# The sample convolution in chunks of two tiles, with two sample buffers, cut in two pieces around a turn

**Profiler page.** The page is one execution under the profiler, slowest core; times in us unless marked ns, Lnnn a source line. Parts: engine busy times, 40 slices in busy tenths (PEclk is TensorE's granted clock), DMA queues, the critical chain, the costliest instruction groups (busy, mean ns, idle before and its releaser), DMA issues. The chain is left out here.

```text
span 11335.4 us, 186162 instructions
## 1 busy us (share of the span) xinstructions
PE 8587.8 (76%) x45952; PEld 5143.0 (45%) x45952; DVE 7426.5 (66%) x17383; ACT 4400.9 (39%) x9710; POOL 5279.4 (47%) x6770
## 2 busy tenths in 40 slices
PE   8888888888888888875666667666666766666774
PEld 4544444555555444442344444444444444444331
DVE  7666666776776666655666666666666666665565
ACT  5555555555555555542222222222222222222345
POOL 2222222222222222226777777777777777774000
PEclk9999999999999999986777778777777787777876
DMA  0000000000000000007677666767766776764205
GB/s 15 13 13 13 13 13 13 13 13 7 8 13 13 13 13 13 7 27 223 197 218 215 209 210 208 214 205 216 216 209 205 212 214 201 214 207 124 97 0 181
DMA packets 374890, 1254.21 MB, mean 111 GB/s; under 512 B 70424, under 2 KB 71960, under 8 KB 359448
## 3 DMA queue, kind: packets, MB, share of 16 engines
q0 software_dynamic: 285696, 950.77, 28.8%
q1 hardware_dynamic: 85640, 265.63, 6.2%
q10 hardware_dynamic: 2448, 25.69, 0.6%
HBM read 1055.68 MB, written 186.12 MB: 110 GB/s over the span
## 5 line engine op out<-in xcount | busy, mean ns | idle before, releaser
L268 POOL DMA_INDIRECT sa_got<-scratch_table,sa_idx x3600 | 4076.6, 1132 | 1275.0 <-issue 1106.7
L902 POOL COPY at_kvsel<-at_kv 128x128 f32 x3136 | 1174.7, 375 | 3757.3 <-issue 3361.4
L335 DVE SCALAR_TENSOR_TENSOR sa_got<-sa_got,sa_frac 128x256 f32<-128x256 f32 (+1 forms) x3600 | 1527.8, 478 | 879.4 <-DMA sa_got<-scratch_table,sa_idx 803.7
L503 PE MATMUL sa_p_turn<-sa_ident,sa_smp 128*128 128x128 f32 (+1 forms) x3600 | 777.5, 341 | 1500.1 <-DVE sa_smp L340 1475.9
L646 ACT ACTIVATE sa_samp<-sa_p_turn 128x384 f32<-128x384 f32 (+1 forms) x1200 | 572.1, 485 | 1994.0 <-PE sa_p_turn L503 1991.9
L503 PEld LDWEIGHTS sa_p_turn<-sa_ident,sa_smp 128*128 128x128 f32 (+1 forms) x3600 | 503.5, 174 | 1782.9 <-issue 1779.2
L1210 DVE SCALAR_TENSOR_TENSOR at_oimg<-at_vpad,at_taps,at_oimg (+1 forms) x1584 | 1093.5, 690 | 114.2 <-DVE at_oimg L1198 67.6
L340 DVE SCALAR_TENSOR_TENSOR sa_smp<-sa_got,sa_frac 128x128 f32<-128x128 f32 (+1 forms) x3600 | 1043.1, 343 | 0.0
L1000 PE MATMUL at_bank<-at_vpad,at_diag 128*128 (+1 forms) x2016 | 885.1, 555 | 0.0
L510 PE MATMUL sa_p_conv<-sa_samp,sa_wdcn 128*128 128x512 f32 (+1 forms) x2016 | 856.6, 582 | 17.8 <-ACT sa_samp L646 17.8
L1353 ACT ACTIVATE at_probT<-at_bank 128x512 f32<-128x512 f32 x784 | 468.2, 597 | 981.6 <-PE at_bank L978 975.5
(11 more groups left out here) (226 smaller groups left out, 14417.9 us busy)
## 6 DMA issues: line engine op xcount, KB each, us to landing
scratch_table<-sa_trow SPq DMA_DIRECT2D x416, 256.0 KB
sa_got<-scratch_table,sa_idx POOLq DMA_INDIRECT x3600
at_flat<-in_x SPq DMA_DIRECT2D x16, 1568.0 KB, 10.2
scratch_after<-at_oimg SPq DMA_DIRECT2D x16, 1568.0 KB, 7.2
sa_shared<-scratch_after SPq DMA_DIRECT2D x16, 1568.0 KB, 8.6
sa_xin<-scratch_after SPq DMA_DIRECT2D x64, 392.0 KB, 5.7
scratch_after<-sa_img ACTq DMA_DIRECT2D x16, 1568.0 KB, 7.7
qu_xin<-scratch_after SPq DMA_DIRECT2D x16, 1568.0 KB, 6.5
```

The costliest lines, as they stand in the source:

```text
L268: pool.indirect_dma_start(out=got[rows, slot, k, :], out_offset=None, in_=tables[j][:, :], in_offset=bass.IndirectOffsetOnAxis(ap=idx[rows ...
L335: dve.scalar_tensor_tensor(out=got[rows, slot, k, 0:2 * C], in0=got[rows, slot, k, 2 * C:4 * C], scalar=frac[rows, j, 3 * g + k, t, 0:1], ...
L503: last = pe.transpose(p_turn[(j + t + g) % 2][:, k * TP:k * TP + m], smp[0:m, g, k, :], ident[0:m, 0:m])
L902: copy = pool.tensor_copy(kvsel[:, buf(odd, v), :, k, :], kv[:, bass.ds(src, 1), :, :].rearrange("c o t p -> c (o t) p"))
```

**Starting point.**

- time, median of three: 11320.4 us
- the profiled execution's own time: 11337.03 us
- its span: 11335.4 us
- TensorE matmul busy: 8587.8 us (76%)
- VectorE busy: 7426.5 us (66%)
- ScalarE busy: 4400.9 us (39%)
- GpSimd busy: 5279.4 us (47%)
- granted TensorE clock, mean over the span: 0.853

**Task.**

```python
for k in range(9):
    s = _bilinear(x, py[..., k], px[..., k])          # sampled at learned offsets
    out = out + jnp.einsum('nchw,oc->nohw', s, wk[:, :, k])
og = out.reshape(N, GN_GROUPS, Cout // GN_GROUPS * H * W)
mu = og.mean(axis=2, keepdims=True)
var = og.var(axis=2, keepdims=True)
og = (og - mu) * jax.lax.rsqrt(var + GN_EPS)
out = og.reshape(N, Cout, H, W) * gn_gamma[None, :, None, None] + gn_beta[None, :, None, None]
return jax.nn.relu(out + x)
```

**Patch.** The chunk becomes two tiles and `samp` gets two buffers, used in turn. The convolution of a chunk no longer ends its last tile: it stands in the tile after, taps 0 to 4 ahead of the turn of the third group and taps 5 to 8 behind it. `result` moves to the end of that tile, `chunk_stats` to the end of the tile after that. The moments of the last two chunks are taken in the next period. The last chunk, one tile of 64 pixels, is still convolved in one piece. An image has 13 chunks where it had 7.

```diff
-CHUNK = 4
+CHUNK = 2
...
-        samp = sb("samp", [C, 9, CHUNK * TP])
+        samp = sb("samp", [C, 2, 9, CHUNK * TP])
...
                     if fold and t == 0:
-                        chunk_stats(f, o, CHUNKS - 1)
+                        for c in (CHUNKS - 2, CHUNKS - 1):
+                            chunk_stats(f, o, c)
                         channel_moments(f)
...
-                    if tiles and t % CHUNK == 0 and t > 0:
+                    if tiles and t % CHUNK == 1 and t > CHUNK:
                         chunk_stats(p, j, t // CHUNK - 1)
...
-            def convolve(p, c, width):
-                pe.wait_ge(S["copied"], at(group(p, min(CHUNK * (c + 1), TILES), 0)))
-                pe.wait_ge(S["y"], at(CHUNKS * p + c))
-                for k in range(9):
-                    last = pe.matmul(p_conv[:, 0:width], wdcn[:, k, :], samp[:, k, 0:width], start=(k == 0), stop=(k == 8))
-                last.then_inc(S["conv"], 1)
+            def convolve(p, j, c, width, taps):
+                if taps[0] == 0:
+                    pe.wait_ge(S["copied"], at(group(p, min(CHUNK * (c + 1), TILES), 0)))
+                    pe.wait_ge(S["y"], at(CHUNKS * p + c))
+                for k in taps:
+                    last = pe.matmul(p_conv[:, 0:width], wdcn[:, k, :], samp[:, (j + c) % 2, k, 0:width], start=(k == 0), stop=(k == 8))
+                if taps[-1] == 8:
+                    last.then_inc(S["conv"], 1)
...
+                    due = tiles and t >= CHUNK and t % CHUNK == 0
+                    if due:
+                        convolve(p, j, t // CHUNK - 1, CHUNK * TP, range(0, 5))
                     if tiles:
                         turn_group(p, j, t, 2)
+                    if due:
+                        convolve(p, j, t // CHUNK - 1, CHUNK * TP, range(5, 9))
...
-                    if tiles and t % CHUNK == CHUNK - 1:
-                        convolve(p, t // CHUNK, CHUNK * TP)
-                    elif tiles and t == TILES - 1:
-                        convolve(p, t // CHUNK, LAST)
+                    if tiles and t == TILES - 1:
+                        convolve(p, j, t // CHUNK, LAST, range(0, 9))
...
                 if t % CHUNK == 0 and g == 0:
-                    act.wait_ge(S["conv"], at(CHUNKS * p + t // CHUNK))
-                act.activation(samp[:, 3 * g:3 * g + 3, t % CHUNK * TP:t % CHUNK * TP + m],
+                    act.wait_ge(S["conv"], at(CHUNKS * p + t // CHUNK - 1))
+                act.activation(samp[:, (j + t // CHUNK) % 2, 3 * g:3 * g + 3, t % CHUNK * TP:t % CHUNK * TP + m],
...
-                    if tiles and t % CHUNK == CHUNK - 1:
-                        result(p, j, t // CHUNK, CHUNK * TP, fold)
-                    elif tiles and t == TILES - 1:
+                    if tiles and t >= CHUNK and t % CHUNK == 0:
+                        result(p, j, t // CHUNK - 1, CHUNK * TP, fold)
+                    if tiles and t == TILES - 1:
                         result(p, j, t // CHUNK, LAST, fold)
```

**After the run.** Faster: a run takes 1.7% less time than it did.

The kernel after took 11121.3 us (median of four runs, 11108.81 to 11147.4) beside 11319.97 us for the kernel before on the same chip: the ratio is 0.9825, 95% interval [0.9807, 0.9842]. The profiled execution has a span of 11110.3 us, 225 us less than before. The forecast was 11270 us. The ratios in this document are those on record, estimated over the runs of both kernels; they differ by up to 0.2% from the quotient of the medians.

What follows compares the result with a forecast made beforehand. It took GpSimd's gathers as the bound. Some 4 us less stall an image, 60 us over fifteen, was taken as 50 because gathers may lengthen, giving 11270 us, range 11205 to 11322.

Steps and rivals of the forecast that it cites:

- GpSimd's gathers bound the stage: Where the change acts, 3600 gathers of 1.132 us each, with about 0.306 us of issue between two, set the time.
- the stalls of GpSimd would shrink: GpSimd's waits for VectorE in mid-image: some 4 us less stall an image, 60 us over fifteen.
- 72 us of true stalls: GpSimd waited for VectorE 314 times for 168.3 us; less the ordinary 0.306 us each, 72 us, 0.6% of the time.
- The 90 us that it got from the middle of one image: Stalls of 2.53 and 4.07 us in one image, 6 us beyond ordinary gaps; fifteen such images make about 90 us.
- 72 us are nearly all there is to win: GpSimd's true stalls, 72 us, were nearly all that the change could win.
- a GpSimd that never pauses would meet longer gathers: Gathers take 0.94 us unhindered, 1.132 us on average; without pauses they may lengthen, so 50 us gain was taken, not 60.
- The term: Longer gathers on a GpSimd that never pauses, entered as 10 us lost from the expected gain.
- the pieces of the burst matter through their length: TensorE's convolution burst of 7.89 us becomes half as long, some cut into 2.2 and 1.75 us around the third group's turn.
- the work of TensorE stays the same: On TensorE, the change leaves the amount of work as it was.
- The turn of the offsets, taken as 9.64 us: After the burst in mid-image, turning the offsets takes TensorE another 9.64 us and VectorE never catches up.
- the moments are off the path: The bn_stats become 13 for 7 an image, off the path.

**Why the prediction missed, point by point.**

**The main cause.** The kernel got 199 us faster (11319.97 to 11121.3 us), because TensorE's convolution no longer sets VectorE back by long stretches, and VectorE then catches up less by long runs of instructions with two SBUF inputs, which hold GpSimd's gathers up. Such runs of over 5 us fell from 968 to 678 us in all. In the profile gathers fell from 1132 to 1092 ns, 145.6 us over 3600, and idle time of GpSimd by 77.2 us; together 222.8 of the 225 us by which the span fell. That the length of a gather hangs on VectorE was shown by two kernels that add the same 500 us of VectorE work to the kernel before, one instruction behind each interpolated group of gathers: with an instruction of one SBUF input the kernel took 11169.0 us and gathers 1081 ns, with one of two SBUF inputs 11352.99 us and 1143 ns, beside 11298.38 us and 1132 ns without either. That the stretches of convolution set it off was shown by taking the change apart: with chunks of four tiles in one piece, and all else as after, nothing of the gain was left (11312.22 beside 11300.5 us).

**That GpSimd's gathers bound the stage: right.** In the kernel before and after, and in each that took the change apart, time follows the sum of gather time and the gaps between: 5351.6 us before, 5128.8 us after, and what the span has besides is 5967 to 5984 us in all eight kernels.

**That the stalls of GpSimd would shrink: right, and undersized.** The prediction read 72 us of true stalls, from VectorE waiting behind a burst and then behind the turn of the offsets, and expected 60 of them to go. (The 90 us that it got from the middle of one image is more than that; an image lost 4.8 us by stalls on average, not 6.) All went: the longest wait for VectorE fell from 4.8 to 0.3 us, and idle time by 77.2 us.

**That 72 us are nearly all there is to win, and that a GpSimd that never pauses would meet longer gathers: wrong, and this is the step that failed.** It saw that a gather takes 0.94 us unhindered and 1.132 us on average, did not ask what makes the difference, and took it for something that a GpSimd without pauses may meet more of. The difference was VectorE's: of the 671 us by which the 3600 gathers exceeded their median, 644 stood in gathers that ended 0.82 us after the end of a VectorE instruction. The 103 gathers over 3 us held 364 us of it; after the change 49 are left, with 170 us, while the shorter ones hold 48 us more. The term had been entered as 10 us lost; it was 145.6 us won. Nor were the transfers at a limit before: from 5130 to 10100 us the DMA engines moved 211 GB/s before and 220 GB/s after.

The Trainium skill, page "SBUF — State Buffer", section "Who interferes with whom", says that a VectorE instruction with two SBUF inputs contends with a GpSimd instruction that reads SBUF, and one with a single SBUF input outside the 2-port modes does not. The trace agrees: the gather reads its indices from SBUF, and took 1143 ns on average with the added two-input instruction and 1081 ns with the one-input one. The same section tells of a probe in which tensor_tensor did not stall a DMA; here the added tensor_tensor, from 1132 to 1143 ns, did lengthen the gathers, and for this kind of gather the measurement decides.

**That the pieces of the burst matter through their length: right, but only in part.** The prediction put the gain down to the halved burst. With chunks of two tiles in one piece of 5.03 us the kernel took 11226.66 us beside 11300.5 us (0.9939), with four tiles in two pieces 11211.42 us beside 11298.38 us (0.9906), with both 0.9825, with neither 1.0008. So the cut was worth about as much as the halving. It puts five taps ahead of the third turn, where TensorE waits for VectorE anyway: the idle time before its turns was 1466.5 us with four tiles in one piece and 1330.5 us in the kernel after. Whether the shorter stretches or the place in that idle time do more was not tried apart.

**That the work of TensorE stays the same: not quite, and harmless.** A matmul of 256 columns took 425 ns on average, not half of the 632 ns of 512, so the convolution's busy time rose from 856.6 to 979.9 us, while the kernel got faster. The turn of the offsets, taken as 9.64 us, fell from 9.33 to 6.84 us on average at a higher granted clock; by itself that gave nothing, as it took 7.08 us with chunks of four tiles in one piece (1.0008). **That the moments are off the path: right.** Taking them a tile later, with nothing else changed, gave 11282.82 us beside 11298.38 us (0.9987).

**What to carry to other kernels.**

When an engine's instructions vary in length though their work is the same, ask which other engine was running beside the long ones before putting the excess down to transfers; here shorter gathers gave about twice what the visible stalls gave. An engine that waits behind a long burst is paid for twice: in the wait, and in the catch-up afterwards, when its back-to-back instructions can shut another engine out. Cutting the burst in two around a point where TensorE waits anyway gained here about as much as halving it, and the waits table alone shows little of it.

**What the runs showed of the hardware.**

- A gather issued by GpSimd took 0.94 to 0.95 us alone and up to 6.3 us in the kernel before (6.7 us after) while VectorE ran instructions with two SBUF inputs back to back. Of the 1128 gathers of 1 us or more before, 1078 ended 0.82 us after the end of a VectorE instruction, 1067 times one with two SBUF inputs and 11 times a tensor_scalar with one.
- A bn_stats of 0.42 us with one SBUF input, added behind each group, let 289 gathers in at its start; a tensor_tensor of the same length with two let none in there, and 554 in at its end.
- 502 us of added VectorE work made the kernel 1.2% faster (0.9877), only by letting gathers in earlier.
- Matmuls of 256 columns took 425 ns each on average in this stage where those of 512 columns took 632 ns.
